# Eight linear-attention blocks and a mixture-of-experts layer: the routing stage issued in the same program as the last block

**Profile.** One profiled execution on the slowest core, in us unless ns is written; L12 is line 12 of the kernel. 1 busy time (PEld: TensorE's weight loads), 2 busy tenths in 40 slices (PEclk: granted clock), 3 DMA queues, 4 the chain that ended last, 5 costly groups with the idle time before them and its releaser, 6 DMA issues. The chain is left out here.

```text
span 1346.8 us, 19499 instructions
## 1 busy us (share of the span) xinstructions
PE 1210.5 (90%) x5241; PEld 731.5 (54%) x5241; DVE 1002.2 (74%) x3344; ACT 854.7 (63%) x1438; POOL 699.7 (52%) x848
## 2 busy tenths in 40 slices
PE   6999979779999999999999999999999835788866
PEld 5889844324554455545554555454545424566666
DVE  6999935566888888888888888888888448734445
ACT  2444422268878887887788778877887528823334
POOL 4877821224555455545545554455445447656664
PEclk9999989879999999999999999999999956777879
DMA  2000000030002002002002002002000021235452
GB/s 88 2 1 2 1 24 1 7 142 1 1 0 87 1 0 87 1 1 87 1 1 87 0 1 87 1 2 91 1 0 2 0 79 44 76 114 162 117 178 74
DMA packets 39579, 55.59 MB, mean 41 GB/s; under 512 B 9221, under 2 KB 31207, under 8 KB 37424
## 3 DMA queue, kind: packets, MB, share of 16 engines
q1 hardware_dynamic: 32304, 42.01, 9.4%
q0 software_dynamic: 7168, 12.34, 3.2%
HBM read 39.90 MB, written 25.18 MB: 48 GB/s over the span
## 5 line engine op out<-in xcount | busy, mean ns | idle before, releaser
L651 PE MATMUL bank<-xt,wf 128*128 128x512 f32 x512 | 240.9, 593 | 0.1
L711 ACT ACTIVATE c_h<-bank,wf 128x512 f32<-128x512 f32 x256 | 175.7, 687 | 99.3 <-PE bank L651 85.7
L677 PE MATMUL bank<-c_h,wf 128*128 128x512 f32 x512 | 230.2, 592 | 0.0
L456 DVE TENSOR_SCALAR c_ln_xn<-bank,c_ln_mv,c_ln_rstd 128x128 f32<-128x128 f32 x512 | 174.7, 404 | 18.4 <-POOL c_ln_rstd L449 14.9
L436 DVE BATCH_NORM_STATS2 c_ln_st<-bank 128x6 f32<-128x128 f32 x512 | 114.1, 286 | 83.7 <-PE bank L429 83.6
L677 PEld LDWEIGHTS bank<-c_h,wf 128*128 128x128 f32 x512 | 97.0, 190 | 120.5 <-issue 120.5
L651 PEld LDWEIGHTS bank<-xt,wf 128*128 128x128 f32 x512 | 92.1, 190 | 92.6 <-issue 90.4
L449 POOL TENSOR_TENSOR c_ln_rstd<-c_ln_var,mhalf 128x4 f32<-128x4 f32 x128 | 131.6, 1028 | 10.0
L826 POOL TENSOR_TENSOR c_qz<-c_qf,c_z 128x512 f32<-128x512 f32 x64 | 81.0, 1266 | 105.5 <-ACT c_z L732 105.5
L831 POOL TENSOR_TENSOR c_ln_y<-c_g,xt 128x512 f32<-128x512 f32 x64 | 80.9, 1264 | 90.2 <-ACT c_g L739 90.2
L839 POOL TENSOR_TENSOR c_ln_y<-c_g,xt 128x512 f32<-128x512 f32 x64 | 82.1, 1282 | 65.1 <-ACT c_g L747 65.1
(11 more groups left out here) (221 smaller groups left out, 2600.6 us busy)
## 6 DMA issues: line engine op xcount, KB each, us to landing
contrib<-zeros SPq DMA_DIRECT2D x16, 1024.0 KB, 6.0
d_wgu<-in_wgu SPq DMA_DIRECT2D x32, 192.0 KB, 2.5
d_wd<-in_wd SPq DMA_DIRECT2D x32, 96.0 KB, 3.0
wf<-in_w SPq DMA_DIRECT2D x8, 258.0 KB, 3.0
rows<-d_side SPq DMA_DIRECT2D x8, 258.0 KB, 3.3
wf<-in_w SPq DMA_DIRECT2D x8, 256.5 KB, 3.2
xt<-in_xt SPq DMA_DIRECT2D x8, 256.0 KB, 5.4
rows<-base SPq DMA_DIRECT2D x8, 256.0 KB, 4.2
```

What stands on the lines that cost most here:

```text
L456: ts = dve.tensor_scalar(L.xn[:, c % L.ring, j, :], L.fwd[:, j * D:(j + 1) * D], L.mv[:, j, 0:1], L.rstd[:, c % 2, j:j + 1], ALU.subtract, ...
L651: pe.matmul(b_h[j % 2][:], k.wf1[:, g % 2, j * P:(j + 1) * P], k.xt[:, at(c)], start=True, stop=True).then_inc(hp_done, 1)
L677: mm = pe.matmul(b_g[:], k.wf2[:, g % 2, j * D:(j + 1) * D], h[:, c % 2, j, :], start=j == 0, stop=j == NF - 1)
L711: act.activation(h[:, c % 2, j, :], b_h[j % 2][:], ACT.Gelu_apprx_tanh, bias=k.wf1[:, g % 2, FF + j:FF + j + 1]).then_inc(hg_done, 1)
```

**Starting point.**

| | us |
|---|---|
| time, median of 3 runs | 1346.9 (1346.52 to 1348.01) |
| profiled execution: its own time | 1348.61 |
| profiled execution: span | 1346.8 |
| TensorE busy in the span | 1210.5 (90%) |
| VectorE busy | 1002.2 (74%) |
| ScalarE busy | 854.7 (63%) |
| GpSimd busy | 699.7 (52%) |

**Task.**

```python
x = L0_attn_x                                   # 8 x 512 tokens, D = 128
x = ln(x + attn0(x)); x = ln(x + ffn0(x))       # attention over heads, then a SiLU-gated FFN
x = ln(x + blocks(x))                           # 8 blocks, below
x = ln(x + moe(x))                              # below

# one block, weights of its own
Q = elu(x @ Wq + bq) + 1; K = elu(x @ Wk + bk) + 1; value = x @ Wv + bv
KV = sum_s(K * value); Ksum = sum_s(K)          # over the 512 tokens of a sequence
V = Q * KV / (Q * Ksum + 1e-6)
x = ln(gelu(V @ Wo + bo) + x) * ln1_s + ln1_b
x = ln(gelu(gelu(x @ W1 + b1) @ W2 + b2) + x) * ln2_s + ln2_b

# moe: 64 experts, 8 of them per token, at most 64 tokens per expert (first come, first served)
probs = softmax(x @ router_w.T); w, ids = top_k(probs, 8); w = w / sum(w)
pos = running count of earlier (token, choice) pairs of the same expert; valid = pos < 64
y[e] = (silu(xb[e] @ w_gate[e]) * (xb[e] @ w_up[e])) @ w_down[e]     # xb[e]: the expert's tokens
routed = sum over a token's valid choices of w * y
shared = (silu(x @ sg) * (x @ su)) @ ws_down
moe = routed + shared
```

**Change tried.**

`stage_c` and `stage_d` become one function, `stage_cd`, with one program per engine and no barrier between them. From step 64 on (`FROM = N`, the first step without new projections) every engine issues a step of the blocks and then a step of the routing; routing chunk c waits for the last block's output of sequence c. The routing uses banks that the blocks have stopped using. Buffers that were separate share three arenas. ScalarE's first four routing steps use no exponential; chunks 0 to 2 get theirs together in the fifth. The exponentials of the top 8 are one operation, and VectorE sums them; the rank matmuls of a chunk come one step later. The fold multiplies bf16 instead of f32, with two matmuls of the shared expert ahead of it. Five of the 24 pieces of the shared expert come ahead of the expert loop, the rest one per step from its first step. Gathered rows have 12 buffers instead of 8, and the store of pair t follows the gather of pair t+8 instead of t+4. In the final sum the masks are made four tiles ahead, and the statistics and the output follow fewer tiles behind. The weights of a block have one semaphore instead of six.

```diff
-def stage_c(nc, k, a):
+def stage_cd(nc, k, a):
...
-    AHEAD = 4
+    GU = 12
+    AHEAD = 8
...
-        def weights(eng, here, g):
-            eng.wait_ge(here[g % 2], 16 * (g // 2) + 16)
+        def weights(eng, g):
+            eng.wait_ge(k.block_in[g % 2], 96 * (g // 2) + 96)
...
-    hi_i, ..., fold = ..., sb("fold", [P, 8, P])          diag = sb("diag", [P, NG * 2 * P])
+    hi_i, ..., fold = ..., sb("fold", [P, 8, P], BF16)    diag = sb("diag", [P, NG * 2 * P], BF16)
...
-        b_lg, b_cnt, b_tab, b_pos, b_fwd, b_back, b_fold = ps[0], ps[1], ps[2:4], ps[4], ps[5], ps[6], ps[7]
+        d_fwd, d_back, d_lg, d_tab, d_pos, d_fold = ps[0], ps[1], ps[2], (ps[3], ps[5]), ps[4], ps[2]
+        d_cnt = ps[4][:, TPC * E:TPC * E + E]
-        ROUTE = NC + 4
-        EXPERTS = PAIRS + AHEAD
-        SUM = NT + 2 * G
+        ROUTE = NC + 5
+        FROM = N
+        QUIET = 4
+        EXPERTS = PAIRS + 2
+        early = [(c, part) for c in range(2) for part in range(3)][:5]
+        late = [(c, part) for c in range(NC) for part in range(3)][5:]
+        LEAD = 4
+        LATE = G + 2
+        SUM = NT + LATE
...
 # every engine (GpSimd from FROM - 1):
+            for s in range(FROM + ROUTE):
+                if s < STEPS:
+                    c_step(s)
+                if s >= FROM:
+                    d_step(s - FROM)
...
 # TensorE, the fold
+            pe.wait_ge(x_ready, NC + N)
+            pe.wait_ge(zt_done, NC)
+            for c, part in early[:2]:
+                shared(c, part)
             pe.wait_ge(diag_done, 2)
...
             mm.then_inc(fold_mm, 1)
+            for c, part in early[2:]:
+                shared(c, part)
...
 # ScalarE, routing
-                if (c := of(s, 2, NC)) is not None:
+                if s == QUIET:
+                    act.preload_act_table_set(EXP_LN_SET)
+                for c in (range(QUIET - 1) if s == QUIET else (s - 2,) if QUIET < s < NC + 2 else ()):
...
-                    for j in range(TPC):
-                        i = act.activation(e8[:, j, :], m8[:, c % 3, j, :], ACT.Exp, bias=nm1[:, c % 3, j:j + 1], accum_out=den[:, c % 2, j:j + 1])
+                    act.activation(e8[:, c % 4, :, :], d8[:, c % 4, :, :], ACT.Exp).then_inc(e8_done, 1)
...
 # GpSimd, routing
+                    pool.wait_ge(rstd_done, c + 1)
+                    pool.tensor_tensor(nmr[:, c % 2, :], nmean[:], rstd[:, c % 2, :], ALU.mult).then_inc(nmr_done, 1)
                 if (c := of(s + 1, 0, NC)) is not None:
+                    pool.wait_ge(x_ready, N + c + 1)
...
                     pool.tensor_tensor(y[:, c % 2, :], k.xt0[:, at(c)], k.xt[:, at(c)], ALU.add).then_inc(y_done, 1)
...
 # GpSimd, experts
-                    if t >= U:
-                        pool.wait_ge(tr_done, t - U + 1)
+                    if t >= GU:
+                        pool.wait_ge(tr_done, t - GU + 1)
...
 # ScalarE, the sum
-            for s in range(SUM):
-                if (t := of(s, 0, NT)) is not None:
-                    if t >= 4:
-                        act.wait_ge(sum_done, t - 3)
-                    act.activation(keep[:, t % 4, :], k.ident[:], ACT.Copy, scale=valid[:, t:t + 1]).then_inc(keep_done, 1)
-                if (t := of(s, G, NT)) is not None and t % G == G - 1:
+            for s in range(-LEAD, SUM):
+                if 0 <= (t := s + LEAD) < NT:
+                    if t >= U:
+                        act.wait_ge(sum_done, t - U + 1)
+                    act.activation(keep[:, t % U, :], k.ident[:], ACT.Copy, scale=valid[:, t:t + 1]).then_inc(keep_done, 1)
+                if (t := of(s, 2, NT)) is not None and t % G == G - 1:
...
-                if (t := of(s, 2 * G, NT)) is not None:
+                if (t := of(s, LATE, NT)) is not None:
```

More of the change, by code:

```diff
@@ L627, in clear @@
             def clear(g):
-                for i in range(2):
-                    sp.dma_start(contrib[:, g * 4096 + i * 2048:g * 4096 + (i + 1) * 2048], k.zeros[:]).then_inc(cleared, 16)
+                for i in range(4):
+                    sp.dma_start(contrib_p[:, g * 4096 + i * 1024:g * 4096 + (i + 1) * 1024], k.zeros[:]).then_inc(cleared, 16)
             clear(0)
@@ L637, in _, with load_pair @@
             sp.dma_start(k.wsd[:], a["wsd"]).then_inc(k.ws_in, 16)
-            sp.wait_ge(cleared, BLOCKS * 32)
+            def load_pair(t):
+                sp.dma_start(wgu[:, t % U, :, :], a["wgu"][t * P:(t + 1) * P, :].rearrange("p (h w) -> p h w", h=2)).then_inc(w_in[t % U], 16)
+                sp.dma_start(wd[:, t % U, :, :], a["wd"][t * FE:(t + 1) * FE, :].rearrange("p (h w) -> p h w", h=2)).then_inc(w_in[t % U], 16)
+            sp.wait_ge(wo_done, N)
+            sp.wait_ge(kv_done, N)
+            for t in range(U):
+                load_pair(t)
+            rows = lambda c, cols: k.rows[c * CH:(c + 1) * CH, cols].rearrange("(j p) w -> p j w", p=P)
+            for c in range(NC):
+                sp.wait_ge(xn_done, c + 1)
+                sp.dma_start(rows(c, slice(0, D)), k.base[:, tiles(c), :]).then_inc(x_out, 16)
+                sp.wait_ge(maskf_done, c + 1)
+                sp.wait_ge(e8_done, c + 1)
+                sp.wait_ge(rden_done, c + 1)
+                sp.dma_start(rows(c, slice(D, D + SIDE)), side[:, c % 4, :, :]).then_inc(side_out[c % 4], 16)
+            for t in range(U, PAIRS):
+                sp.wait_ge(yp_done, t - U + 1)
+                load_pair(t)
+            for t in range(NT):
+                sp.wait_ge(out_done, t + 1)
+                sp.dma_start(a["out"][t * P:(t + 1) * P, :], out[:, t % U, :]).then_inc(o_out[t % U], 16)
+            for i in range(U):
+                sp.wait_ge(o_out[i], 16 * (NT // U))
         @block.tensor
@@ L651, in w1_half, with c_step @@
                         pe.matmul(b_h[j % 2][:], k.wf1[:, g % 2, j * P:(j + 1) * P], k.xt[:, at(c)], start=True, stop=True).then_inc(hp_done, 1)
-            for s in range(STEPS):
+            def c_step(s):
                 if i := item(s, A_N1):
@@ L661, in _ @@
                     if c == 0:
-                        weights(pe, k.wqkv_in, g)
+                        weights(pe, g)
                     pe.wait_ge(x_ready, n + 1)
@@ L701, in _, with fwd, d_step @@
                     norm_back(pe, k, L2, n, c)
+            def fwd(c):
+                pe.wait_ge(y_done, c + 1)
+                if c >= 1:
+                    pe.wait_ge(xn_done, c)
+                else:
+                    pe.wait_ge(qf_done, N)
+                for j in range(TPC):
+                    mm = pe.transpose(d_fwd[:, j * D:(j + 1) * D], y[:, c % 2, j * D:(j + 1) * D], k.ident[:])
+                mm.then_inc(fwd_done, 1)
+            def d_step(s):
+                if s < NC:
+                    fwd(s)
+                if (c := of(s, 1, NC)) is not None:
+                    pe.wait_ge(xn_done, c + 1)
+                    if c >= 1:
+                        pe.wait_ge(zt_done, c)
+                    else:
+                        pe.wait_ge(kf_done, N)
+                    for j in range(TPC):
+                        mm = pe.transpose(d_back[:, j * D:(j + 1) * D], k.base[:, c * TPC + j, :], k.ident[:])
+                    mm.then_inc(back_done, 1)
+                if (c := of(s, 2, NC)) is not None:
+                    m = mask[:, c % 2, :, :]
+                    pe.wait_ge(const_done, 6)
+                    pe.wait_ge(mask_done, c + 1)
+                    if c >= 1:
+                        pe.wait_ge(pos8_done, c)
+                        pe.wait_ge(cntb_done, c)
+                    else:
+                        pe.wait_ge(hg_done, N * NF)
+                    pe.matmul(d_pos[:, 0:TPC * E], far_tri[:], m.rearrange("p j e -> p (j e)"), start=True, stop=False, skip_group_check=True)
+                    for i in range(TPC - 1):
+                        n = TPC - 1 - i
+                        mm = pe.matmul(d_pos[:, (i + 1) * E:TPC * E].rearrange("p (j e) -> p j e", e=E), k.ones[:],
+                                       m[:, i:i + 1, :].to_broadcast([P, n, E]), start=False, stop=(c == 0 and i == TPC - 2), skip_group_check=True)
+                    if c >= 1:
+                        mm = pe.matmul(d_pos[:, 0:TPC * E].rearrange("p (j e) -> p j e", e=E), identb[:],
+                                       cnt[:].unsqueeze(1).to_broadcast([P, TPC, E]), start=False, stop=True, skip_group_check=True)
+                    mm.then_inc(pos_done, 1)
+                    if c < NC - 1:
+                        if c >= 1:
+                            pe.matmul(d_cnt, identb[:], cnt[:], start=True, stop=False)
+                        for i in range(TPC):
+                            mm = pe.matmul(d_cnt, k.ones[:], m[:, i, :], start=(c == 0 and i == 0), stop=i == TPC - 1)
+                        mm.then_inc(cnt_done, 1)
+                if (c := of(s, 1, NC)) is not None:
+                    pe.wait_ge(zt_done, c + 1)
+                    if c >= 1:
+                        pe.wait_ge(lgc_done, c)
```

(188 more changed lines are left out.)

869 lines of the change are left out of this document (329 added, 540 removed).

**Forecast.** The prediction took a serial tail to set the end: idle engines in the drain, VectorE-bound routing, GpSimd-bound experts and final gathers. Gains of 30 + 5 + 12 + 4 = 51 us gave 1296 us, range 1274 to 1318.

**Effect.** The edit saved 2.5% of the run time.

The changed kernel takes 1312.38 us (median of 4 runs, 1310.92 to 1313.91); its ratio to the kernel before is 0.9752, 95% interval 0.9724 to 0.9779. That is 34 us less, inside the range, 16 us above the predicted 1296. The profiled execution took 1313.29 us, its span, the stretch that the profile covers, is 1311.6 us.

What follows compares the result with a forecast made beforehand.

Steps and rivals of the forecast that it cites:

- Overlap of the drain with routing: Last block's drain and routing: five routing steps run inside the drain's steps, fold starts near 1145, gain about 30 us.
- A merged step of drain and routing: In the drain: in-order queues make a merged step about 12 us against a drain step's 9.1, drain ending near 1102.
- The later routing steps: Routing after the drain: the remaining, partly emptying steps need about 43 us at routing's VectorE-bound pace.
- The fold: Fold's matmuls: 16 cheaper bf16 passes replace 32 taking 7.09 us, shared work fills the wait ahead; gain 5 us.
- The experts: Expert stage, 101.6 us: eight pairs of lead instead of four remove 12 us of waiting beyond GpSimd's 83 us issue.
- The final sum: Final gathers, GpSimd-bound: shorter lags take 4 us off the 19 us between the last issue shown and the end.
- The path to a slower time: Experts: TensorE held at clock 0.50 makes 101.6 us about 143; with half the overlap lost, 1364 us; slower chance 0.03.

**Why the prediction was right in direction and short on the overlap.**

The main cause of the measured 34 us is the expert stage (12.7 us), where GpSimd's stores now follow its gathers by eight pairs instead of four; then come the routing stage (11.3), the fold (5.7) and the final sum (4.4), and another 1.1 us lie ahead of the drain. The forecast was 51 us, and more than all of the difference is in the routing stage, which was to give 30. The stated range of 1274 to 1318 us held the time by its width, with the largest term at little over a third of its size.

- **Overlap of the drain with routing, forecast 30 us, measured 11.3: this term failed, in both of its steps, the merged steps and the later ones.**
  - *A merged step of drain and routing was to take about 12 us.* From the drain's start to the routing's sixth step five merged steps took 73.4 us, 14.7 each, nearly the 16.2 of a drain step and a routing step in a row. With the routing moved behind the drain and all else kept, the kernel took 1320.1 us against 1312.4, and the same work took 81.2 us instead of 73.4: the overlap hides under 8 us. I had taken idle engines for free room: VectorE was busy 46.6 of the 73.4 us and TensorE 51.8. Each engine issues the blocks' step and then the routing's step, and both are chains that go through all engines, so that VectorE's routing work stands ahead of the drain's next normalization while TensorE waits up to 10.13 us for it. That the order matters, with the amount of work the same, is shown for the last merged step: with the drain's last normalizations moved ahead of routing work this wait fell to 5.22 us and the five steps took 70.1 us. In the merged step before it the same move changed the wait only from 5.65 to 5.41 us. So moving the normalization accounts for 3.3 of the 13 us that the merged steps ran over (73.4 against 60 us); for the rest it is argued from the chain, not shown. TensorE's clock is a rival for some of it: in the last merged step it ran at 0.50, its level of 1.2 GHz, and a group of four transposes took 1.08 us against 0.63 two steps earlier at 1.00. No run removed that.
  - *The later routing steps were to keep their pace, 43 us.* They took 50.3 us, as long as without overlap (50.1), against 43.2 before. Most of the loss comes from the postponed exponentials, which I had counted only as a saving of table loads: a batch for three chunks and a table load hold up ScalarE behind the drain. With the batch one step earlier the later steps took 45.6 us, 4.7 of the lost 7, and the kernel 1305.6 us; the other 2.4 us were not traced. GpSimd's 8.0 us wait for a store was not the price itself: with buffers enough to remove it the later steps took 48.1 us and the kernel 1311.0.
  - What did come is two thirds overlap and one third rearrangement: 7.7 us and 3.7 us net. Without any overlap the drain and the first five routing steps took 81.2 us against 91.7 before, and the later steps took 6.9 us of that back.
- **The fold, forecast 5 us, measured 5.7: right by size.** Its matmuls fell from 7.09 us for 32 at a granted clock of 0.50 to 0.63 us for 16 in bf16 at 1.00, and the clock was no part of the forecast. Two matmuls of the shared expert run just ahead of the fold; data type, clock and these matmuls were not tried apart.
- **The experts, forecast 12 us, measured 12.7: right, and for the reason given, fewer waits of GpSimd for results behind a longer lead; the 12 itself was a judgment.** With four pairs of lead instead of eight and all else kept, GpSimd's wait for results was 22.0 us instead of 6.3, the stage took 105.0 us instead of 88.8 and the kernel 1325.3 us.
- **The final sum, forecast 4 us, measured 4.4: right, and in the place given.** From the last gather's issue to the end it took 12.7 us instead of 17.5, while the gathers themselves took as long as before. The forecast's 19 us were counted from the last issue but one, at 1328.05 us. Masks, statistics and output were moved together and not tried apart.
- **The path to a slower time, TensorE at half clock through the experts, did not happen:** that stage ran at a mean granted clock of 0.78, between the levels of 1.2 and 2.4 GHz, and GpSimd waited for results in only 6.3 of its 88.8 us.

Interleaving stages whose busiest engines differ is a strategy that the Trainium skill names too ("Perfetto Trace Analysis", section "Optimization Strategy"). The traces agree only in part: 7.7 us for 35.6 us of routing put beside the drain, as long as the order within each queue was blocks first, routing second.

Three things stay open. The first merged steps also run over, with GpSimd's routing work ahead of the first normalization of the blocks in the chain; that was not moved. With both the normalization moved and the exponentials one step earlier, the stretch from the drain's start to the fold still takes 114.7 us, against 103 in the forecast. And how much of the time that these two moves save is their own is open: the runs of one and the same kernel, with the normalization moved, took 1310.0 to 1310.7 us at a mean granted clock of 0.951 to 0.953 and 1302.1 to 1305.0 at 0.958 to 0.959.

**What to carry to other kernels.**

When two stages are merged in in-order queues, take the merged step as nearly the sum of the two chains (here 73.4 us merged against 81.2 in a row); idle shares do not say what an overlap will hide. Then look, step by step, for the place where the order inside a queue makes another engine wait (here it paid in one step of the two that were tried). When work is put off to save something, look at what stands behind it later: here postponing the exponentials by one step less gave back 4.7 us of the steps behind. A lead for indirect transfers pays by the waits that it removes (eight pairs instead of four: 16 us of stage); the floor below which it cannot help follows from the issue times (64 transfers at about 1.29 us, 83 of the stage's 88.8 us). Before a difference of a few microseconds is put down to an edit, compare the granted clocks of the runs.

**What the runs showed of the hardware.**

VectorE's one-hot operation took 1.22 or 1.23 us in four of its eight steps in the changed kernel. It took 2.34 us where GpSimd's addition had started 20 ns earlier:

```profile
1094.94 1.28 POOL L1443 TENSOR_TENSOR c_y<-xt 128x512 f32<-128x512 f32 x1
1094.96 2.34 DVE L1224 TENSOR_TENSOR c_hot_lo<-c_lo_of,c_lo 128x2048 bf16<-128x2048 bf16 x1
```

and with routing after the drain, where VectorE came first by 110 ns, it was GpSimd that took longer:

```profile
1103.40 1.24 DVE L1224 TENSOR_TENSOR c_hot_lo<-c_lo_of,c_lo 128x2048 bf16<-128x2048 bf16 x1
1103.51 2.25 POOL L1443 TENSOR_TENSOR c_y<-xt 128x512 f32<-128x512 f32 x1
```

In both pairs the second took about 1 us longer than by itself, nearly as long as the first ran. The Trainium skill says that a VectorE instruction with two inputs in SBUF contends with a GpSimd instruction that reads it, and that issue order decides which one waits ("SBUF — State Buffer", section "Who interferes with whom"); these rows agree. The changed kernel had two such meetings of about 1 us, one of them inside TensorE's wait of 10.13 us; with the normalization moved the one-hot operation never took more than 1.51 us.

TensorE's clock fell in one run and not in another after the same wait. After 3.23 us without a matmul the changed kernel's next stretch ran at a mean granted clock of 0.66, between the levels of 1.2 and 2.4 GHz:

```profile
1059.00:1064.00 5.00, 4.99 (x14) 2.41 (x14) 3.39 (x14) 1.14 (x2) 1.22 (x2) 0.66 0.30 78
```

After a wait of 3.24 us the kernel with the earlier exponentials, whose program is the same up to there, stayed at 1.00:

```profile
1057.30:1062.00 4.70, 4.63 (x16) 2.15 (x16) 3.28 (x14) 2.02 (x3) 1.22 (x2) 1.00 0.25 65
```

Over a whole execution the clock goes with larger differences: the kernel with the normalization moved took 1302.11 us at a mean granted clock of 0.959 and 1310.52 at 0.951.
